# Ranked rows of the first pass: mask times count on VectorE in both halves of one row of three, turned with one product a block

## The diff under test

Per ranked row a pair says for its two halves whether VectorE multiplies (True). In the third row of a body both halves are now True: its first half is multiplied too, behind the scan of the second half, and is turned with one product a block. `INSERT` and `INSERT_LAST` stay as they are.

```diff
-SINGLE = (False, True)
+SINGLE = ((False, True), (False, True), (True, True))
+
+def single(i):
+    return SINGLE[i % (2 * SCANNED) // 2][i % 2]
+
+def singles(i):
+    return sum(single(n) for n in range(i))
...
-                    if not SINGLE[half]:
+                    if not single(i):
                         for lo, hi in COLUMNS:
                             nc.tensor.matmul(to[lo:hi, :], halves[:, SCAN_0 + cols:SCAN_0 + cols + D],
                                              minus_ident[:, :], start=True, stop=False)
                     for upper, (lo, hi) in enumerate(COLUMNS):
                         last = nc.tensor.matmul(to[lo:hi, :], two[:, upper, cols:cols + D],
-                                                (minus_ident if SINGLE[half] else big_ident)[:, :],
-                                                start=SINGLE[half], stop=True)
+                                                (minus_ident if single(i) else big_ident)[:, :],
+                                                start=single(i), stop=True)
...
-                    if not half and not SINGLE[1]:
-                        dve.wait_ge(row_counts, m)
...
-                if half:
+                if half and single(2 * i):
+                    dve.wait_ge(row_scans, singles(2 * SCANNED) * body + singles(2 * i + 1))
+                elif half:
                     dve.wait_ge(row_counts, m)
...
                 scanned = nc.vector.tensor_tensor_scan(scan, odds, evens, start, ALU.add, ALU.add)
-                if not SINGLE[half]:
-                    scanned.then_inc(row_counts, 1)
-                    return
-                scanned.then_inc(row_scans, 1)
-                dve.wait_ge(row_scans, SCANNED * body + i + 1)
+                scanned.then_inc(row_scans if single(2 * i + half) else row_counts, 1)
+                if single(2 * i + half) and half:
+                    if single(2 * i):
+                        count_masks(body, i, 0)
+                    count_masks(body, i, 1)
+
+            def count_masks(body, i, half):
+                cols = slice(PAIRED * half, PAIRED * half + PAIRED)
+                scan = halves[:, SCAN_0 + PAIRED * half:SCAN_0 + PAIRED * half + PAIRED]
+                dve.wait_ge(row_scans, singles(2 * SCANNED) * body + singles(2 * i + 2))
                 nc.vector.tensor_tensor(two[:, :, cols], two[:, :, cols],
                                         scan.unsqueeze(1).to_broadcast([P, 2, PAIRED]), ALU.mult)\
                     .then_inc(row_counts, 1)
```

More of the change, by code:

```diff
@@ L773, in write_row_byte @@
                         act.wait_ge(row_spilled[m % 4], 16 * ((m - 2 * SPILL_ROW) // 4))
-                nc.scalar.activation(to, bank(turn_bank(i, n, last_tile)), ACT.Relu, bias=odd[:, int(SINGLE[half]):int(SINGLE[half]) + 1])\
+                nc.scalar.activation(to, bank(turn_bank(i, n, last_tile)), ACT.Relu, bias=odd[:, int(single(i)):int(single(i)) + 1])\
                     .then_inc(row_bytes, 1)
```

## The computation

```python
# layer 0
e   = concat(par_u * (diag_u * x_u @ W_u) + x_u, par_i * (diag_i * x_i @ W_i) + x_i)
h   = adj @ (adj.T @ e)
x   = layernorm(x + layernorm(h) * gamma + beta + x)
# layer 1
mask = (adj != 0)
rank = cumsum(mask, axis=1)                  # count of nonzeros so far in the row
deg  = rank[:, -1:]
k    = minimum(deg, 100)
pos  = rank - (deg - k)
w    = mask * where(pos > 0, 0.5 ** (k - pos), 0)
x    = layernorm(x + w @ (x @ weight) + bias)
```

## Baseline

| | before |
|---|---|
| median of the runs | 678.23 us |
| the profiled execution, its own time | 678.01 us |
| its span in the profile | 676.1 us |
| mean granted clock | 0.997 |
| TensorE (PE) busy | 656.2 us, 97% |
| VectorE (DVE) busy | 462.7 us, 68% |
| ScalarE (ACT) busy | 369.3 us, 55% |
| DMA | 239.51 MB, mean 354 GB/s |
| chain that ended last | PE 85%, DMA 5%, DVE 4%, ACT 3% |
| L934 masks / L946 scans / L952 multiplies | about 1.49 / 2.85 / 1.49 us each |

### Profiler output for the unedited kernel

The page is one execution under the profiler, slowest core; times in us unless marked ns, Lnnn a source line. Parts: engine busy times, 40 slices in busy tenths (PEclk is TensorE's granted clock), DMA queues, the critical chain, the costliest instruction groups (busy, mean ns, idle before and its releaser), DMA issues.

```text
span 676.1 us, 17581 instructions
## 1 busy us (share of the span) xinstructions
PE 656.2 (97%) x7432; PEld 387.0 (57%) x7432; DVE 462.7 (68%) x493; ACT 369.3 (55%) x516; POOL 25.0 (4%) x59
## 2 busy tenths in 40 slices
PE   8999999999999999799999999999999999999995
PEld 5665555555545555577765555666566666465552
DVE  5989999999999998423346462864624615768884
ACT  2465656666656575776667666231411412677772
POOL 2101000000101000000000000000000000000000
PEclk9999999999999999999999999999999999999998
DMA  8999999999999999799999999999999997835401
GB/s 363 423 421 412 420 416 418 409 400 427 393 428 385 428 403 424 274 338 380 382 377 354 362 357 379 401 409 372 412 417 403 409 407 306 311 116 197 158 1 78
DMA packets 32689, 239.51 MB, mean 354 GB/s; under 512 B 3328, under 2 KB 3712, under 8 KB 11904
## 3 DMA queue, kind: packets, MB, share of 16 engines
q1 hardware_dynamic: 29040, 225.59, 83.7%
q10 hardware_dynamic: 3600, 13.20, 4.8%
HBM read 224.35 MB, written 14.42 MB: 353 GB/s over the span
## 4 chain that ended last, share of the span: by engine, by line
PE 85%; DMA 5%; DVE 4%; ACT 3%; issue 1%; ACTq 0%; DVEq 0%
PE psum L514 23%; PE psum L653 23%; PE psum L628 18%; PE psum L546 8%; DMA w_spill<-stage 4%; PE psum L673 4%; PE psum L678 4%; PE psum L543 4%; DMA low<-small 1%; DVE halves L946 1%; PE psum L606 1%; DVE halves L934 1%; DVE halves L1048 1%; ACT stage L848 1%; ACT w_bytes L774 1%
## 5 line engine op out<-in xcount | busy, mean ns | idle before, releaser
L653 PE MATMUL psum<-adj,t 128*64 128x256 f32 x1600 | 207.3, 379 | 0.0
L774 ACT ACTIVATE w_bytes<-psum,odd 128x512 f32 (+1 forms) x200 | 129.5, 685 | 88.9 <-PE psum L546 87.2
L514 PE MATMUL psum<-adj,e_now 128*64 128x512 f32 x640 | 170.2, 593 | 0.1
L653 PEld LDWEIGHTS psum<-adj,t 128*64 128x64 f32 x1600 | 116.3, 137 | 58.1 <-issue 0.5
L946 DVE TENSOR_TENSOR_SCAN halves<-halves 128x1280 bf16<-128x1280 bf16 x48 | 137.0, 2854 | 1.7
L628 PE MATMUL psum<-halves,hi_mid 128*64 128x512 bf16 x800 | 100.2, 380 | 1.4 <-DVE halves L1048 1.2
L1056 DVE TENSOR_SCALAR halves<-adj 128x2560 bf16<-128x2560 f32 x32 | 47.6, 1494 | 77.4 <-DMA adj<-adj_cols 60.0
L543 PEld LDWEIGHTS psum<-minus_ident,halves 128*64 128x64 bf16 x960 | 58.0, 110 | 21.8 <-issue 17.6
L546 PEld LDWEIGHTS psum<-big_ident,halves 128*64 128x64 bf16 x960 | 56.3, 110 | 22.9 <-issue 22.2
L628 PEld LDWEIGHTS psum<-halves,hi_mid 128*64 128x64 bf16 x800 | 44.9, 110 | 37.6 <-issue 2.7
L543 PE MATMUL psum<-minus_ident,halves 128*64 128x128 bf16 x960 | 65.3, 219 | 0.3 <-DVE halves L946 0.3
(11 more groups left out here) (89 smaller groups left out, 583.4 us busy)
## 6 DMA issues: line engine op xcount, KB each, us to landing
adj<-adj_cols SPq DMA_DIRECT2D x80, 1280.0 KB, 8.2
adj<-adj_rows SPq DMA_DIRECT2D x64, 1280.0 KB, 9.8
t<-adj_rows SPq DMA_DIRECT2D x16, 1280.0 KB, 10.1
adj<-w_spill SPq DMA_DIRECT2D x8, 1280.0 KB, 6.1
w_spill<-hi_mid ACTq DMA_DIRECT2D x8, 640.0 KB, 8.5
w_spill<-stage ACTq DMA_DIRECT2D x8, 640.0 KB, 9.0
adj<-row_spill SPq DMA_DIRECT2D x2, 1280.0 KB, 7.2
w_bytes<-x_cols SPq DMA_DIRECT2D x1, 1280.0 KB, 6.0
```

What stands on the lines that cost most here:

```text
L514: last = nc.tensor.matmul(bank(c // 2)[low_row:low_row + D, :], e_now[:, r, :], a_slot(j % A_RING)[:, k * CHUNK:(k + 1) * CHUNK], start=fi ...
L653: last = nc.tensor.matmul(h_of(s)[upper * D:(upper + 1) * D, :], t[:, block, :], adj[:, tile % RING, at + c0:at + c1], start=block == 0, s ...
L774: nc.scalar.activation(to, bank(turn_bank(i, n, last_tile)), ACT.Relu, bias=odd[:, int(SINGLE[half]):int(SINGLE[half]) + 1])\
```

## Timing with the edit

Slower: a run takes 6.8% more time than it did.

The kernel takes 723.08 us after the change (median of 4 runs, 722.18 to 724.21) against 677.18 us before: the ratio is 1.0679, 95% interval 1.0657 to 1.0701. It is 46 us slower. The profiled execution has a span of 720.3 us against 676.1, and a mean granted clock of 0.962 against 0.997.

What follows compares the result with a forecast made beforehand. The prediction took TensorE, waiting in order for VectorE's late multiply, to bound the kernel. Seven borders at 2.8 us (19.6 us) plus 4.7 us in the last body gave 24 us, hence 702 us, range 694 to 709.

Steps and rivals of the forecast that it cites:

- What bounds the first pass: First pass: TensorE's waits set the end; VectorE, with 1.49 us more a body, would still just fit some 31.9 us.
- The turns saved, 1.1 us a body: Third row's first half: five turns with one product a block instead of two cost TensorE 1.1 us less.
- The stall: Border between bodies: the third row's first half is ready at about 175.44, 4.1 us after TensorE comes to it.
- The prediction's other step: Border between bodies: TensorE cannot work ahead, since the mask of the next body's third row waits for its turns.
- The cost of a border, 2.8 us: Each border between bodies: 4.1 - 1.1 - 0.2 = 2.8 us lost, seven times, 19.6 us.
- a short wait absorbed: Border between bodies: a short wait of 0.2 us that TensorE's longer idle time there takes in.
- The last body, 4.7 us: Last body: the half is taken up already in slot 22; waiting grows by some 5.8 us against 1.1 saved: 4.7 us.
- The second pass starts later and follows TensorE too: Second pass: it starts later by the first pass's summed loss, 24 us, and follows TensorE too.
- The other side: First pass: VectorE runs ahead, hiding the late multiply; about 673 us; chance of faster by over 0.5%: 0.04.

## Review

### Why the prediction was wrong

**The main cause.** TensorE turns (transposes) the halves of the ranked rows, a bank of blocks a turn, between its products with `e`. In the third ranked row of a body VectorE now multiplies the first half only behind the second half's scan, and TensorE takes it up by an unchanged table. It comes to the half 4.1 to 4.4 us before it is multiplied, at each of seven borders between bodies, and a little over 6 us before it in the last body. It stands idle, and its granted clock falls from 1.00 to 0.50 at the end of every stall or shortly behind it. With only the wait of the change put into the kernel before, with no multiply added and no turn saved, the kernel took 723.37 us against 676.02; after the change it takes 723.08 us. With TensorE kept at work through the stall by products that nothing reads, the late multiply untouched, the clock stayed at 1.00 and the kernel took 701.1 us. So of the 46 us some 25 are the stalls, less what the turns save, and some 21 are the slow clock behind them (19 by the two profiled executions).

**What bounds the first pass: right.** The prediction said that TensorE sets the end there, and VectorE's sum would just fit. In the kernel after, TensorE is busy through the rest of a body once its clock is back (21.09 of 21.09 us). VectorE's sum fits with nothing to spare: with the multiply added its instructions of a body take 31.9 us back to back (32.98 us less a wait of 1.08, in the kernel whose turns were moved to fit), and a body took 31.87 us before.

**The turns saved, 1.1 us a body: right in size.** At full clock two single turns take 0.45 us as before. The gain lies wholly inside the loss.

**The stall: right.** The prediction worked out that the half would be ready 4.1 us after TensorE comes to it. In the fourth body 4.35 us were lost, of which the trace shows 4.18 as idle; the seven idle times are 4.10 to 4.19 us. The prediction's other step, that TensorE can't work ahead since the next mask waits for its turns, held too: the bodies stay 37.51 us apart and nothing is made up.

**The cost of a border, 2.8 us: wrong, and this is the step that failed.** The prediction summed 4.1 (stall) - 1.1 (turns saved) - 0.2 (a short wait absorbed) and took all products behind the stall at the speed they had in the kernel before. The clock was missing in that sum. After the change the granted clock is 0.50 from 158.3 to near 163.9 us, four products with `e` take 1.71 us instead of 0.86, and a border costs 5.64 us. Over all seven borders, from the first mask of the third row in the first body (37.75 us before, 37.62 after) to that in the last (261.50 before, 297.95 after), the loss is 36.6 us against the 19.6 forecast. In the kernel that kept TensorE at work the same stretch (38.16 to 282.05 us) grew by 20.1 us: the forecast's sum held once the clock did. The first two bodies after the change had less of the slow clock, 3.3 and 3.4 us at half speed, and took 36.30 and 36.49 us.

The Trainium skill's page "TensorE: Matmul & The Clock Gate", section "Part 1: The HAM clock gate (the "warmup" mystery)", says that TensorE's array gets either all of its clock pulses or half of them, 2.4 or 1.2 GHz, and that idleness takes it to the lower. This trace agrees: 0.50 behind every stall of four microseconds, 1.00 in the same place when filling products were there.

**The last body, 4.7 us: the stall right, the clock again missing.** The prediction took a stall longer by 5.8 us, less 1.1 us of turns saved. From the mask of its third row to the transposes that end the pass it was 9.95 us before and 18.38 after, 8.4 us more; with TensorE kept at work it was 15.45, 5.5 more. The idle time there was 6.12 us, and the products behind it ran at 0.50.

**The second pass starts later and follows TensorE too: right in length.** From the transposes to the end it takes 404.65 us before and 403.97 after. Its first products too ran partly at half speed, with a granted clock of 0.66 over their first 5 us against 1.00 before; where the length was made up again is not shown.

**The other side,** a multiply hidden by slack elsewhere and about 673 us, did not come about. The late multiply was not hidden, and VectorE had no time to let a saving show: with the turns moved to fit, a body took 32.98 us, still over the 31.87 of before, and 31.9 of it were VectorE's own work.

The terms forecast gave 24 us and 702 us, and the range ended at 709: it had room for stalls of another length, and none for what a stall does to the work behind it.

### What to carry to other kernels

A producer that is late by some four microseconds at the border of a loop cost more here than its lateness. Where TensorE stands idle like that, look at the granted clock behind the gap, and add to the sum half of the time that it stays at 0.50. To see which part of a loss is which, put the wait alone into the old kernel, and fill the gap with idle products in the new one: these two runs separate the added work, the stall and the clock. Before an instruction is added to a second engine, add up that engine's own work too: here it had nothing to spare. An instruction put in order behind others also delays whatever is ready earlier; when its place changes, the table that says who takes its result must change with it.

### What the runs showed of the hardware

- An idle time of 4.1 to 4.2 us in a stretch otherwise full was followed by the lower clock at each of the seven borders, while in the kernel with the turns moved the clock was 1.00 behind idle times of 0.3 to 1.6 us. For how long it stays low differs from border to border with gaps of the same length: 3.3 us at half speed in the first, 3.4 in the second, 5.6 in the fourth, and 3.4 at the fourth in the kernel with the wait alone.
- The fall need not come in the gap. At the second border after the change the granted clock is 1.00 through the whole gap, and the first three turns behind it take 0.69 us (84.34 to 85.03), full speed, before it falls. In the kernel with the wait alone the windows view has 1.00 for the whole gap; the turns behind it step by 0.06 us at first, and by 0.11 only from about 0.6 us on. In its timeline of TensorE:

```profile
161.23 0.23 PE L543 MATMUL psum<-minus_ident,halves 128*64 128x128 bf16 x2
161.29 0.23 PE L546 MATMUL psum<-big_ident,halves 128*64 128x128 bf16 x2
...
161.68 0.33 PE L543 MATMUL psum<-minus_ident,halves 128*64 128x128 bf16 x2
161.79 0.33 PE L546 MATMUL psum<-big_ident,halves 128*64 128x128 bf16 x2
```

- 18 filling products of 128 x 512 bf16 a border, 3.9 us of work that nothing reads, and 26 in the last body made the kernel some 21 us faster than it was without them.
